# One more slot of embedding rows copied row by row instead of gathered, in step 4 of a recommendation kernel

## What was changed

In step 4, the second half of table 24 (128 rows) is no longer gathered but copied row by row: rows 0 to 63 by SyncE, 64 to 127 by ScalarE, two batches of 32 on each queue, right after step 4's four batches. They land in a tile of their own, `extra`, which VectorE copies into place in step 4's `move_fetched`. The pace spreads 352 gathers over 34 batches, where it was 11 for each of 32. 398 gathers are left.

```diff
-PACE = 11
+BATCHES = STEPS * PARTS + 2
+PACED = 352
+EXTRA_STEP, EXTRA_TABLE = 4, FETCHED - 1
...
+        extra = sb("extra", [P, DIM])
...
         def keep_pace(engine, part):
 
-            i, n = divmod(PACE * part, STEP_COLS)
+            i, n = divmod(PACED * part // BATCHES, STEP_COLS)
             i, r = divmod(i * NR + min(n // 8, NR - 1) - 1, NR)
             if i >= 0:
                 engine.wait_ge(rows_landed[r], (i + 1) * (32 * GATHERED[r]))
...
             for i in range(STEPS):
                 for q in range(PARTS):
-                    keep_pace(sp, i * PARTS + q)
+                    keep_pace(sp, i * PARTS + q + (2 if i > EXTRA_STEP else 0))
                     places = load_places(mybir.EngineType.SP, 0, q, i)
                     for j in range(PART):
                         sp.dma_start(landing(i, 0, q * PART + j), emb_bytes[bass.ds(places[j], ROW_BYTES)])\
                             .then_inc(fetch_landed[0][i], 16)
+                if i == EXTRA_STEP:
+                    for q in range(2):
+                        keep_pace(sp, (i + 1) * PARTS + q)
+                        places = load_places(mybir.EngineType.SP, 0, q, STEPS + 1)
+                        for j in range(PART):
+                            p = 0 * DIM + q * PART + j
+                            sp.dma_start(extra[p:p + 1, :].bitcast(U8), emb_bytes[bass.ds(places[j], ROW_BYTES)])\
+                                .then_inc(extra_landed[0], 16)
...
                         for t in range(first, first + GATHERED[r]):
-                            for h in range(2):
-                                gather(i * STEP_COLS + 2 * t + h, half(t, h), rows_landed[r])
+                            alone = (i, t) == (EXTRA_STEP, EXTRA_TABLE)
+                            for h in range(1 if alone else 2):
+                                gather(i * STEP_COLS + 2 * t + h, half(t, h), rows_landed[r], 32 if alone else 16)
...
                 dve.wait_ge(rows_turned, i * NR + NR)
+                if i == EXTRA_STEP:
+                    for h in range(2):
+                        dve.wait_ge(extra_landed[h], 16 * 64)
+                    nc.vector.tensor_copy(rows[:, EXTRA_TABLE, DIM:], extra[:, :])
                 nc.vector.tensor_copy(rows[:, FETCHED, :], fetched[:, i, :]).then_inc(fetched_moved, 1)
```

More of the change, by code:

```diff
@@ L191, in build @@
         late_tables_t = sb("late_tables_t", [P, 32], I32)
-        fetch_raw = sb("fetch_raw", [2 * PARTS, (STEPS + 1) * PART], I32)
-        fetch_neg = sb("fetch_neg", [2 * PARTS, (STEPS + 1) * PART], I32)
-        fetch_at = sb("fetch_at", [2 * PARTS, (STEPS + 1) * PART], I32)
+        fetch_raw = sb("fetch_raw", [2 * PARTS, (STEPS + 2) * PART], I32)
+        fetch_neg = sb("fetch_neg", [2 * PARTS, (STEPS + 2) * PART], I32)
+        fetch_at = sb("fetch_at", [2 * PARTS, (STEPS + 2) * PART], I32)
         late_fetch_base = sb("late_fetch_base", [2 * PARTS, PART], I32)
         fetched = sb("fetched", [P, STEPS, 2 * DIM])
+        extra = sb("extra", [P, DIM])
         x_t = sb("x_t", [DENSE, BATCH])
@@ L248, in build @@
         late_fetch_landed = sem("late_fetch_landed")
+        extra_landed = [sem(f"extra_landed{h}") for h in range(2)]
         late_fetch_base_ready = sem("late_fetch_base_ready")
@@ L387, in _ @@
             sp.dma_start(wt1_sb[:, :, :], wt1.rearrange("(k p) n -> p k n", p=P)).then_inc(top_loaded, 16)
-            sp.wait_ge(fetch_done, 5)
+            sp.wait_ge(fetch_done, 6)
             for i in range(STEPS):
                 for q in range(PARTS):
-                    keep_pace(sp, i * PARTS + q)
+                    keep_pace(sp, i * PARTS + q + (2 if i > EXTRA_STEP else 0))
                     places = load_places(mybir.EngineType.SP, 0, q, i)
@@ L432, in begin, with gather @@
                 pool.sem_inc(gathers_begun, 1)
-            def gather(c, to, landed):
+            def gather(c, to, landed, n=16):
                 nc.gpsimd.indirect_dma_start(to, None, emb_rows,
-                                             bass.IndirectOffsetOnAxis(idx_row[:, c:c + 1], 0)).then_inc(landed, 16)
+                                             bass.IndirectOffsetOnAxis(idx_row[:, c:c + 1], 0)).then_inc(landed, n)
             def half(slot, h):
@@ L861, in _ @@
             nc.scalar.activation(probs[:, 0:1], ones[:, 0:1], ACT.Sigmoid).then_inc(table_ready, 1)
-            act.wait_ge(fetch_done, 5)
+            act.wait_ge(fetch_done, 6)
             for i in range(STEPS):
                 for q in range(PARTS):
-                    keep_pace(act, i * PARTS + q)
+                    keep_pace(act, i * PARTS + q + (2 if i > EXTRA_STEP else 0))
                     places = load_places(mybir.EngineType.Activation, 1, q, i)
@@ L870, in _ @@
                             .then_inc(fetch_landed[1][i], 16)
+                if i == EXTRA_STEP:
+                    for q in range(2):
+                        keep_pace(act, (i + 1) * PARTS + q)
+                        places = load_places(mybir.EngineType.Activation, 1, q, STEPS + 1)
+                        for j in range(PART):
+                            p = 1 * DIM + q * PART + j
+                            act.dma_start(extra[p:p + 1, :].bitcast(U8), emb_bytes[bass.ds(places[j], ROW_BYTES)])\
+                                .then_inc(extra_landed[1], 16)
             act.wait_ge(d_ready, CHUNKS)
@@ L1124, in _ @@
                     dve.wait_ge(late_fetch_base_ready, 1)
-                    nc.vector.scalar_tensor_tensor(out=neg[:, most:], in0=raw[:, most:], scalar=0, in1=late_fetch_base[:, :],
-                                                   op0=ALU.max, op1=ALU.add).then_inc(fetch_done, 1)
-                    dve.wait_ge(fetch_done, 4)
+                    nc.vector.scalar_tensor_tensor(out=neg[:, most:most + PART], in0=raw[:, most:most + PART], scalar=0,
+                                                   in1=late_fetch_base[:, :], op0=ALU.max, op1=ALU.add).then_inc(fetch_done, 1)
+                    nc.vector.tensor_scalar(neg[:, most + PART:], raw[:, most + PART:], 0, EXTRA_TABLE * VOCAB, ALU.max, ALU.add)\
+                        .then_inc(fetch_done, 1)
+                    dve.wait_ge(fetch_done, 5)
                     nc.vector.tensor_scalar(at, neg, ROW_BYTES, None, ALU.mult).then_inc(fetch_done, 1)
@@ L1169 @@
     late_fetch_idx[0:4] = late_idx[:, 2 * COPIED_L + COPIED_H].reshape(4, PART)
+    extra_idx = np.zeros((2, PARTS, PART), np.int32)
+    extra_idx[:, 0:2] = idx[:, EXTRA_STEP, EXTRA_TABLE, 1].reshape(2, 2, PART)
+    extra_idx = extra_idx.reshape(2 * PARTS, PART)
     arrays = {
@@ L1175 @@
         "idx": np.concatenate([idx[:, 0:STEPS - 1, 0:FETCHED].reshape(P, LAST_COLS), pair_idx, last[:, FETCHED - 1], late_idx], 1),
-        "fetch_idx": np.concatenate([fetch_idx, late_fetch_idx], 1),
+        "fetch_idx": np.concatenate([fetch_idx, late_fetch_idx, extra_idx], 1),
         "emb": get("L0_rec_emb"),
```

## The computation

```python
x = relu(dense @ Wb0 + bb0); x = relu(x @ Wb1 + bb1)
d = relu(x @ Wb2 + bb2)                            # 2048 x 64
sp = emb[arange(26)[None, :], sparse_idx]          # 26 tables of 12500 x 64, float32
T = concatenate([sp, d[:, None, :]], axis=1)       # 2048 x 27 x 64
Z = einsum('bnd,bmd->bnm', T, T)
inter = Z[:, li, lj]                               # the 351 pairs below the diagonal
h = concatenate([d, inter], axis=1)
h = relu(h @ Wt0 + bt0); h = relu(h @ Wt1 + bt1)
p = sigmoid(h @ Wt2 + bt2)                         # 2048 values
```

## Baseline

| | |
|---|---|
| time, median of 3 | 857.95 us (857.52 to 858.82) |
| the profiled execution | 857.33 us, span 855.6 us |
| TensorE (PE) busy | 322.3 us, 38% |
| VectorE (DVE) busy | 252.4 us, 30% |
| GpSimd (POOL) busy | 378.5 us, 44% |
| gathers (L435) | x399, 376.7 us busy, mean 944 ns |
| row copies into `fetched` | x1024 on SyncE's queue, x1024 on ScalarE's |

### Its profile

How to read it: one execution, slowest core, us unless ns; L and a number is a source line. 1 busy time by engine, 2 the same in 40 slices (tenths; PEclk the granted TensorE clock), 3 DMA queues, 4 the chain that set the end, 5 groups by cost and what they waited for, 6 DMA issues and landing times.

```text
span 855.6 us, 12004 instructions
## 1 busy us (share of the span) xinstructions
PE 322.3 (38%) x3235; PEld 228.5 (27%) x3235; DVE 252.4 (30%) x411; ACT 19.0 (2%) x46; POOL 378.5 (44%) x407
## 2 busy tenths in 40 slices
PE   4718661282013610183113620164113722054824
PEld 1203231171013600072002610153002611054614
DVE  6013452072022532062221530152321632032311
ACT  0000000000000000000000000000000000002211
POOL 6771663526552563606643463706644336700000
PEclk9756785585555855566555855567555855567766
DMA  6430221202321132202311132302312011100000
GB/s 190 28 26 9 25 21 14 22 11 22 21 18 13 18 23 14 26 3 24 25 15 15 15 23 14 26 4 26 23 15 17 14 14 23 26 4 1 3 3 1
DMA packets 20729, 17.87 MB, mean 21 GB/s; under 512 B 11955, under 2 KB 13244, under 8 KB 20665
## 3 DMA queue, kind: packets, MB, share of 16 engines
q0 software_dynamic: 12768, 13.10, 18.4%
q1 hardware_dynamic: 5178, 3.76, 1.5%
q10 hardware_dynamic: 2732, 0.51, 0.4%
HBM read 17.33 MB, written 0.01 MB: 20 GB/s over the span
## 4 chain that ended last, share of the span: by engine, by line
SPq 46%; issue 40%; PE 7%; POOL 3%; DVE 2%; ACT 1%; DMA 0%; another core or an unknown queue 0%; ACTq 0%; DVEq 0%
SPq L395 40%; SPq L340 6%; POOL rows L435 3%; PE ps_gram L557 2%; PE ps_t L694 1%; PE ps_t L673 1%; PE ps_feat L673 1%; PE ps_gram L577 1%; DVE vecs_mv L940 0%; DVE gram_s L976 0%; PE ps_turn L530 0%; PE ps_t L684 0%; DMA fetched<-in_emb 0%; DVE vecs_st L940 0%; PE ps_t L638 0%
## 5 line engine op out<-in xcount | busy, mean ns | idle before, releaser
L435 POOL DMA_INDIRECT rows<-in_emb,idx_row x399 | 376.7, 944 | 370.3 <-issue 367.2
L557 PE MATMUL ps_gram<-vecs_mv,vecs_st 128*32 128x54 f32 x1792 | 69.7, 293 | 182.4 <-issue 150.4
L557 PEld LDWEIGHTS ps_gram<-vecs_mv,vecs_st 128*32 128x32 f32 x1792 | 52.1, 169 | 201.4 <-issue 165.7
L508 PE MATMUL ps_turn<-ident,rows 128*128 128x128 f32 x182 | 34.8, 337 | 180.2 <-DVE rows L934 164.4
L940 DVE COPY vecs_mv<-ps_turn 64x512 f32<-64x512 f32 (+1 forms) x98 | 96.4, 984 | 0.7
L976 DVE STREAM_TRANSPOSE gram_s<-ps_gram 128x864 f32<-128x864 f32 x15 | 16.2, 1083 | 215.3 <-PE ps_gram L557 212.3
L508 PEld LDWEIGHTS ps_turn<-ident,rows 128*128 128x128 f32 x182 | 25.4, 170 | 191.3 <-issue 176.2
L694 PE MATMUL ps_t<-wt_sb,ht_t 128*128 128x256 f32 x128 | 44.4, 496 | 69.7 <-issue 47.4
L940 DVE COPY vecs_st<-ps_turn 128x512 f32<-128x512 f32 (+1 forms) x49 | 47.3, 966 | 14.4 <-remote 8.5
L694 PEld LDWEIGHTS ps_t<-wt_sb,ht_t 128*128 128x128 f32 x128 | 28.6, 240 | 84.0 <-issue 53.3
L486 PE MATMUL ps_t<-hb,wb_sb 128*128 128x512 f32 x64 | 36.7, 738 | 22.4 <-DVE hb L887 18.7
(11 more groups left out here) (97 smaller groups left out, 265.7 us busy)
## 6 DMA issues: line engine op xcount, KB each, us to landing
fetched<-in_emb ACTq DMA_DIRECT2D x1024, 0.2 KB
fetched<-in_emb SPq DMA_DIRECT2D x1024, 0.2 KB
rows<-in_emb,idx_row POOLq DMA_INDIRECT x399
rows<-in_emb SPq DMA_DIRECT2D x128, 0.2 KB
wt_sb<-in_wt SPq DMA_DIRECT2D x1, 1024.0 KB
wb_sb<-in_wb SPq DMA_DIRECT2D x1, 512.0 KB
wt_early_sb<-in_wt_early SPq DMA_DIRECT2D x1, 512.0 KB
wt_late_sb<-in_wt_late SPq DMA_DIRECT2D x1, 512.0 KB
```

Of the source, the lines that this page charges most:

```text
L435: nc.gpsimd.indirect_dma_start(to, None, emb_rows, bass.IndirectOffsetOnAxis(idx_row[:, c:c + 1], 0)).then_inc(landed, 16)
L508: turned = nc.tensor.transpose(ps_turn[r % 2][:, j, :], rows[:, first + j, :], ident[:, :])
L557: summed = nc.tensor.matmul(ps_gram[32 * v:32 * v + 32, b, g * 2 * VECS:(g + 1) * 2 * VECS], vecs_st[:, c, :], vecs_mv[:, c, :, :].rearran ...
```

## A guess before measuring

The prediction took SyncE's row copies to bound the kernel: 857.95 + 25.0 (two extra batches) - 0.7 (one gather less) + 0.2 (new column's copy and index arithmetic) = 882.4 us, range 878 to 887 us.

## On the chip

New time over old: 1.029, so slower.

The changed kernel takes 882.94 us (median of 8 runs, 880.53 to 885.5) where the kernel before took 857.99 us in the same comparison (8 runs, 854.97 to 860.15): 24.95 us more, a ratio of 1.029 with a 95% interval of 1.027 to 1.0311. The forecast was 882.4 us in a range of 878 to 887 us. The profiled execution took 883.34 us, its span is 881.6 us.

What follows compares the result with a forecast made beforehand.

Steps and rivals of the forecast that it cites:

- What bounds the kernel: Whole kernel: SyncE's row copies, not the gathers, set the time; gathers hold 3% of the chain that ended last.
- both queues count alike: Row copies: ScalarE copies the other half of the columns at SyncE's pace; each queue gets two more batches in step 4.
- the undisturbed rate: Extra batches in step 4: 12.5 us per batch where no gather runs, against 30.3 us beside gathers.
- The size of a batch: End of step 4: two extra batches while GpSimd is idle, 2 x 12.5 = 25.0 us, all on the path.
- What comes off for the gather: Step 4: one gather of 1.25 us less lets SyncE copy faster for that long, worth about 0.7 us.
- the pace holds no batch: SyncE's queue: no place found in the chain where a batch waits for its pace; a slightly earlier pace starts nothing sooner.
- the strongest rival: Batches wait for their pace, extra copies fill idle queue time: 856.7 us; chances given: faster 0.03, within 0.2% 0.03.

## Looking back

### Why the prediction was right, and where it was not

**What bounds the kernel: right.** The forecast put the kernel's end down to SyncE's queue, which issues the row copies one after another from the first step to the last. The main cause of the measured 24.95 us is the 64 copies and two loads of addresses that the change adds to that queue. With ScalarE's half of the extra copies alone the kernel took 859.72 us, where the kernel before took 865.13 us on the same chip; with SyncE's half alone it took 886.57 us. The trace of the changed kernel has them at 12.94 + 12.50 = 25.44 us, and the 128 late copies that SyncE makes after step 7 begin 25.79 us later than before. The rest of the queue is not equal to a microsecond from one execution to the next: the stretch from step 5 to the late copies took 261.48 us in the profiled kernel before and 264.47 and 262.78 us in two profiled executions of the changed kernel.

**That both queues count alike: wrong.** The prediction said that ScalarE copies the other half at the same pace, and priced the two batches of either queue at the undisturbed rate. The traces show ScalarE ahead: its last copy of step 7 starts at 762.4 us and SyncE's at 790.2 us in the kernel before, and in the changed kernel its extra copies run from 479.0 to 527.8 us, 48.8 us, most of it beside gathers, instead of 25 us beside none, and are issued before SyncE's begin. The sum was not hurt, because only the later queue enters it. But it means that half of the 128 row copies of this change cost nothing that could be seen. Why ScalarE is ahead is not shown. With its half alone it ended only 3.6 us ahead of SyncE, so the room was nearly used up.

**The size of a batch: right.** 12.5 us was read off a batch of the kernel before that ran while no gather did. The reason given, that GpSimd would have to stand idle during the extra batches, is in the trace: idle from 521 to 558.34 us, 37.35 us instead of 12.18. That idle time is the sign of the cost and not its cause. In a kernel whose VectorE no longer waited for the extra rows in step 4, GpSimd's wait there fell to 13.34 us, the wait of the next step rose to 37.88 us, where the changed kernel had 10.82 us, and the kernel was still 2.6% slower than before.

**What comes off for the gather: too small to be shown.** The forecast allowed 0.7 us for one gather less, as SyncE issues faster without it. The kernel before with only that gather left out measured 855.93 us against 857.0 us, a ratio of 0.999 with an interval of 0.9971 to 1.0008, which takes in both 0.7 us and nothing. In the traces, SyncE went from its third load of addresses in step 4 to the first load behind that step's copies in 54.92 us in the kernel before, in 54.29 us without the gather, and in 54.65 and 54.79 us in two executions of the changed kernel. All three are shorter, by 0.13 to 0.63 us.

**That the pace holds no batch: right, as far as it was tried.** Before each batch SyncE waits for a number of gathers, which is meant to keep its queue level with them. If these waits held SyncE, the extra copies would fill idle time of its queue and the kernel come out at 856.7 us: that was the strongest rival. With SyncE's waits removed from the changed kernel the ratio to before was 1.026 (1.021 to 1.031), beside 1.029 and 1.0271 with them, and the extra batches took 12.95 and 12.49 us. ScalarE's waits stayed.

The DMA engines were not short where the time was lost. In the 23 us in which SyncE issued its extra copies they were 1% busy and moved 2 GB/s. The Trainium skill, in "Perfetto Trace Analysis", section "What "DMA-bound" means", counts a sequencer that is solid with DMA issues as a bound of its own, beside the DMA engines; the trace agrees in that stretch, where SyncE issued one copy after another. The Trainium skill, in "DMA: Bandwidth & Descriptors", section "Issuing engines are not separate DMA queues", says that issuing from several engines saves only the time that the sequencer needs to start the DMA, usually small beside the DMA itself. Here that time decided: 64 copies of 256 bytes held SyncE for 23.19 us, and the kernel with 64 extra copies on ScalarE alone was 26.85 us faster than the one with 64 on SyncE alone.

**Open.** With ScalarE's half alone the kernel was 0.7% faster than before (0.9907 to 0.9951), and the missing gather, at 0.9971 to 1.0008, does not explain it. Neither ScalarE's later place nor the looser pace was tried for it.

### What to carry to other kernels

Before work is moved from one engine to another, see which of them the chain of waits lies on. GpSimd, with 44% the engine with most busy time here, stood idle for 12.18 us at the end of step 4 until a queue that has no busy line at all had delivered its rows. So a gather taken off it was worth nothing that could be told from zero, and 64 copies put on that queue cost the time that it needed to issue them. Where two queues share a job in halves, look at when each one ends, and price an addition by the one that ends later. A stall that shows at one place may only be where a long queue is next waited for: if the wait is taken away, the stall comes back at the next one and the time stays, look at the queue's whole length.

### What the runs showed of the hardware that was not expected

While gathers run, SyncE issues a copy about every 0.70 us instead of every 0.32 us, and the change comes from one copy to the next. The chain of the kernel after, where the spacing falls some 4 us after the start of the last gather of the stretch (520.05 us):

```profile
522.64 0.68 issue
523.32 0.70 SPq L401
524.12 0.23 SPq L401
524.44 0.23 SPq L401
524.76 0.23 SPq L401
```

TensorE slows down with it, though its instructions are no DMAs. The timeline of the kernel before, beside gathers and just after the last of them, which began at 457.60 us:

```profile
447.21 0.28 PE L557 MATMUL ps_gram<-vecs_mv,vecs_st 128*32 128x54 f32 x1 [1.17 <-issue]
...
449.31 0.25 PE L557 MATMUL ps_gram<-vecs_mv,vecs_st 128*32 128x54 f32 x1 [1.81 <-issue]
...
461.91 2.02 PE L557 MATMUL ps_gram<-vecs_mv,vecs_st 128*32 128x54 f32 x75 [0.47 <-issue]
```

One matmul in 0.25 to 0.28 us after over a microsecond of idle time beside the gathers; 75 in 2.02 us after them. SyncE's copies in that trace come faster from 461.92 us on, so both engines speed up at the same moment. A batch of SyncE's extra copies shows the same: 12.94 and 12.50 us without gathers, 30.23 us when one ran beside them. Why engines that issue no gather slow down beside gathers was not tried.
